# One more step of lag in the last attention of a two-layer kernel: another order of rotation, normalisation and projections

### What does this kernel compute?

```python
def _L1_attn_ref(x, q_kernel, k_kernel, v_kernel, out_kernel):
    H, HK, D = (16, 4, 128)
    ...
    def rotate_half(x):
        x1, x2 = jnp.split(x, 2, axis=-1)
        return jnp.concatenate([-x2, x1], axis=-1)
    def apply_rope(u, sin, cos):
        return u * cos[None, :, None, :] + rotate_half(u) * sin[None, :, None, :]
    q = jnp.dot(x, q_kernel).reshape(b, t, H, D)
    k = jnp.dot(x, k_kernel).reshape(b, t, HK, D)
    v = jnp.dot(x, v_kernel).reshape(b, t, HK, D)
    q = apply_rope(q, sin, cos)
    k = apply_rope(k, sin, cos)
    ...
    scores = jnp.einsum('bnqhd,bnkhd->bnhqk', qb, kw).astype(jnp.float32) * scale
    scores = jnp.where(mask[None, :, None], scores, jnp.float32(-1e+30))
    probs = jax.nn.softmax(scores, axis=-1).astype(v.dtype)
    ob = jnp.einsum('bnhqk,bnkhd->bnqhd', probs, vw)
    out = ob.reshape(b, t, H * D)
    return jnp.dot(out, out_kernel)
...
x = x + _L1_attn_ref(_layernorm(x, axis=-1), ...)
x = x + _L1_ffn_ref(_layernorm(x, axis=-1), ...)
```

### What was edited?

PE, ACT and DVE keep the same operations and the same tiles for them; their order in the streams and some of their waits are new.

- Projections go by the list `PROJ5`, and `STEP5` says which belong to which step: the first batch's keys, first queries and values in step 0, in that order; the second batch's keys with the queries of unit 2 and its values with those of unit 3. Before, they stood ahead of the queries of unit 4.
- PE: the transposed probabilities and the value product are those of unit `s-3` and the output product is that of unit `s-4`, one step later than before. In a step the transposes come first, then the projection, the scores, the output product and the value product.
- DVE: the rotation stands ahead of the normalisation of unit `s-2`. The softmax of a unit waits also until the probabilities two units back, in the same buffer, have been transposed.
- ACT: the exponential in step `s` is that of unit `s-2` (before: `s-1`), between the copy of the transposed probabilities of unit `s-3` and the copy of its value product. Key and value copies move with their projections.

```diff
--- before.py
+++ after.py
@@ -54,9 +54,14 @@
 SW = (0, 1, 3, 4)
 
 
-def rope_at(u):
-
-    return u + u // NKV + 1
+PROJ5 = [("k", 0), ("q", 0), ("v", 0), ("q", 1), ("q", 2), ("k", 1), ("q", 3), ("v", 1)] + [("q", u) for u in range(4, 8)]
+ROPE5 = [m for m in PROJ5 if m[0] != "v"]
+STEP5 = {0: [0, 1, 2], 1: [3], 2: [4, 5], 3: [6, 7], 4: [8], 5: [9], 6: [10], 7: [11]}
+
+
+def rope_at(kind, i):
+
+    return ROPE5.index((kind, i))
 
 
 def column(e):
@@ -653,21 +658,25 @@
                 act.wait_ge(in_gu[c], 16 * (turn + 1))
                 gate_up_high(step, (c + 1) % 2, gu1[c], 2 * CW)
 
-            for s in range(B * NKV + 2):
-                b, c = divmod(s, NKV)
-                if s < B * NKV and c == 0:
-                    act.wait_ge(p5_done, 6 * b + 2)
-                    nc.scalar.activation(V5[:, b].rearrange("p g d -> p (g d)"), ps[1][:], ACT.Copy).then_inc(v5_ready, 1)
-                u = s - 1
-                if 0 <= u < B * NKV:
-                    if u % NKV == 0:
-                        turned5(rope_at(u) - 1, KT5[:, u // NKV])
-                    turned5(rope_at(u), QT5[u % 2][:])
-                if 0 <= s - 2:
-                    act.wait_ge(pT5_done, s - 1)
+            def values5(b):
+                act.wait_ge(p5_done, PROJ5.index(("v", b)) + 1)
+                nc.scalar.activation(V5[:, b].rearrange("p g d -> p (g d)"), ps[PROJ5.index(("v", b)) % 2][:],
+                                     ACT.Copy).then_inc(v5_ready, 1)
+
+            for s in range(B * NKV + 3):
+                if s == 1:
+                    turned5(rope_at("k", 0), KT5[:, 0])
+                if 0 <= s - 1 < B * NKV:
+                    turned5(rope_at("q", s - 1), QT5[(s - 1) % 2][:])
+                if s == 1:
+                    values5(0)
+                if 0 <= s - 3:
+                    act.wait_ge(pT5_done, s - 2)
                     nc.scalar.activation(PT5[:].rearrange("p h t -> p (h t)"), ps[3][:], ACT.Copy).then_inc(pT5_ready, 1)
-                    act.wait_ge(o5_done, s - 1)
-                    nc.scalar.activation(OT5[:].rearrange("p h t -> p (h t)"), ps[5][:], ACT.Copy).then_inc(o5_ready, 1)
+                if s == 3:
+                    turned5(rope_at("k", 1), KT5[:, 1])
+                    values5(1)
+                u = s - 2
                 if 0 <= u < B * NKV:
                     act.wait_ge(soft5, u + 1)
                     for h in range(GH):
@@ -675,6 +684,9 @@
                                                     bias=nmax5[:, 1, u * GH + h:u * GH + h + 1],
                                                     accum_out=sum5[:, 0, u * GH + h:u * GH + h + 1])
                     last.then_inc(exp5, 1)
+                if 0 <= s - 3:
+                    act.wait_ge(o5_done, s - 2)
+                    nc.scalar.activation(OT5[:].rearrange("p h t -> p (h t)"), ps[5][:], ACT.Copy).then_inc(o5_ready, 1)
 
                 if s == B * NKV - 3:
                     act.wait_ge(in_sh, 32)
@@ -1083,21 +1095,21 @@
                 nc.vector.tensor_tensor(rope[:, r % 2], rc[:, r % 2], rs[:, r % 2], ALU.add).then_inc(rope_ready, 1)
 
             for s in range(B * NKV + 2):
-                b, c = divmod(s, NKV)
-                if s - 2 >= 0:
-                    u = s - 2
+                for m in STEP5.get(s, ()):
+                    if PROJ5[m] in ROPE5:
+                        rotate(ROPE5.index(PROJ5[m]), m)
+                u = s - 2
+                if 0 <= u:
                     dve.wait_ge(exp5, u + 1)
                     then(nc.vector.reciprocal(sum5[:, 1, u * GH:(u + 1) * GH], sum5[:, 0, u * GH:(u + 1) * GH]))
                     nc.vector.tensor_tensor(P5[:, u % 2], P5[:, u % 2],
                                             sum5[:, 1, u * GH:(u + 1) * GH].unsqueeze(2).broadcast_to([P, GH, P]),
                                             ALU.mult).then_inc(norm5, 1)
-                if s < B * NKV:
-                    if c == 0:
-                        rotate(rope_at(s) - 1, 6 * b)
-                    rotate(rope_at(s), 6 * b + 2 + c)
-                if 1 <= s <= B * NKV:
-                    u = s - 1
+                u = s - 1
+                if 0 <= u < B * NKV:
                     dve.wait_ge(s5_done, u + 1)
+                    if u >= 2:
+                        dve.wait_ge(pT5_done, u - 1)
                     then(nc.vector.scalar_tensor_tensor(
                         out=P5[:, u % 2], in0=ps[4][:].rearrange("p (h k) -> p h k", h=GH), scalar=SCALE,
                         in1=causal.unsqueeze(1).broadcast_to([P, GH, P]), op0=ALU.mult, op1=ALU.add))
@@ -1505,15 +1517,19 @@
             turn(xn, 5, PAUSES[4])
             pe.wait_ge(in_kv5, 16)
 
-            def project5(m, weights):
+            def project5(m):
+                kind, i = PROJ5[m]
                 if m >= 2:
 
-                    b, c = divmod(m - 2, 6)
-                    if c == 1:
-                        pe.wait_ge(v5_ready, b + 1)
+                    if PROJ5[m - 2][0] == "v":
+                        pe.wait_ge(v5_ready, PROJ5[m - 2][1] + 1)
                     else:
-                        pe.wait_ge(rope_mul, b * (NKV + 1) + (c if c == 0 else c - 1) + 1)
-                over_tokens(ps[m % 2][:], m // 6, weights).then_inc(p5_done, 1)
+                        pe.wait_ge(rope_mul, rope_at(*PROJ5[m - 2]) + 1)
+                if kind == "q":
+                    weights = wq5[:, :, i % NKV * GW:(i % NKV + 1) * GW]
+                else:
+                    weights = wkv5[:, :, 0:GW] if kind == "k" else wkv5[:, :, GW:2 * GW]
+                over_tokens(ps[m % 2][:], i // NKV if kind == "q" else i, weights).then_inc(p5_done, 1)
 
             def turn5(r):
                 pe.wait_ge(rope_ready, r + 1)
@@ -1523,21 +1539,36 @@
                     last = tr(ps[2][:, h * P:(h + 1) * P], rope[:, r % 2, h, :], ident)
                 last.then_inc(t5_done, 1)
 
-            for s in range(B * NKV + 3):
-                b, c = divmod(s, NKV)
-                if s < B * NKV:
-                    if c == 0:
-                        project5(6 * b, wkv5[:, :, 0:GW])
-                        project5(6 * b + 1, wkv5[:, :, GW:2 * GW])
-                    if s == 0:
-                        pe.wait_ge(in_w5, 32)
-                    project5(6 * b + 2 + c, wq5[:, :, c * GW:(c + 1) * GW])
+            for s in range(B * NKV + 4):
+                if s == 1:
+                    turn5(rope_at("k", 0))
                 u = s - 1
                 if 0 <= u < B * NKV:
-                    if u % NKV == 0:
-                        turn5(rope_at(u) - 1)
-                    turn5(rope_at(u))
+                    turn5(rope_at("q", u))
                 u = s - 3
+                if 0 <= u < B * NKV:
+                    pe.wait_ge(norm5, u + 1)
+                    if u:
+                        pe.wait_ge(pT5_ready, u)
+                    for h in range(GH):
+                        last = tr(ps[3][:, h * P:(h + 1) * P], P5[:, u % 2, h, :], ident)
+                    last.then_inc(pT5_done, 1)
+                for m in STEP5.get(s, ()):
+                    if m == 1:
+                        pe.wait_ge(in_w5, 32)
+                    project5(m)
+                if s == 3:
+                    turn5(rope_at("k", 1))
+                u = s - 1
+                if 0 <= u < B * NKV:
+                    pe.wait_ge(t5_ready, rope_at("q", u) + 1)
+                    if u:
+                        pe.wait_ge(soft5, u)
+                    for h in range(GH):
+                        last = mm(ps[4][:, h * P:(h + 1) * P], QT5[u % 2][:, h, :], KT5[:, u // NKV, u % NKV, :],
+                                  start=True, stop=True)
+                    last.then_inc(s5_done, 1)
+                u = s - 4
                 if 0 <= u:
                     pe.wait_ge(o5_ready, u + 1)
                     for h in range(GH):
@@ -1545,24 +1576,7 @@
                                   start=(u % NKV == 0 and h == 0), stop=(u % NKV == NKV - 1 and h == GH - 1))
                     if u % NKV == NKV - 1:
                         last.then_inc(proj_done, 1)
-                u = s - 2
-                if 0 <= u < B * NKV:
-                    pe.wait_ge(norm5, u + 1)
-                    if u:
-                        pe.wait_ge(pT5_ready, u)
-                    for h in range(GH):
-                        last = tr(ps[3][:, h * P:(h + 1) * P], P5[:, u % 2, h, :], ident)
-                    last.then_inc(pT5_done, 1)
-                u = s - 1
-                if 0 <= u < B * NKV:
-                    pe.wait_ge(t5_ready, rope_at(u) + 1)
-                    if u:
-                        pe.wait_ge(soft5, u)
-                    for h in range(GH):
-                        last = mm(ps[4][:, h * P:(h + 1) * P], QT5[u % 2][:, h, :], KT5[:, u // NKV, u % NKV, :],
-                                  start=True, stop=True)
-                    last.then_inc(s5_done, 1)
-                u = s - 2
```

(1 more changed line is left out.)

### What did one profiled run look like?

The page is one execution under the profiler, slowest core; times in us unless marked ns, Lnnn a source line. Parts: engine busy times, 40 slices in busy tenths (PEclk is TensorE's granted clock), DMA queues, the critical chain, the costliest instruction groups (busy, mean ns, idle before and its releaser), DMA issues.

```text
span 735.0 us, 10181 instructions
## 1 busy us (share of the span) xinstructions
PE 683.1 (93%) x3474; PEld 515.3 (70%) x3474; DVE 539.7 (73%) x827; ACT 298.1 (41%) x559; POOL 334.6 (46%) x211
## 2 busy tenths in 40 slices
PE   7969899999999999999999989899888878999997
PEld 4565856758667586765865668778645657999997
DVE  3899879797897969979799743466566746666664
ACT  1633324507154270634605041165134543555552
POOL 0483393857939487593854011142100202544540
PEclk9989999999999999999999999899999999999999
DMA  9500000000000000000423260600700011354400
GB/s 320 208 0 2 1 14 2 1 0 15 1 0 0 0 14 0 0 0 0 155 78 126 92 294 1 285 1 0 283 18 0 1 40 42 135 175 150 148 21 14
DMA packets 12078, 48.49 MB, mean 66 GB/s; under 512 B 1808, under 2 KB 2064, under 8 KB 10768
## 3 DMA queue, kind: packets, MB, share of 16 engines
q1 hardware_dynamic: 10896, 46.34, 17.0%
q10 hardware_dynamic: 1152, 1.77, 0.7%
HBM read 47.84 MB, written 0.26 MB: 65 GB/s over the span
## 4 chain that ended last, share of the span: by engine, by line
PE 72%; DVE 16%; issue 4%; ACT 4%; POOL 2%; DMA 1%; DVEq 0%; SPq 0%; ACTq 0%; POOLq 0%
PE ps L1286 13%; PE ps L1265 8%; PE ps L1247 6%; PE ps L1463 6%; PE ps L1465 5%; PE ps L1464 5%; PE ps L1278 4%; PE ps L1279 4%; PE ps L1280 3%; PE ps L1401 2%; PE ps L1232 2%; PE ps L1446 2%; PE ps L1367 2%; PE ps L1269 2%; ACT P L674 2%
## 5 line engine op out<-in xcount | busy, mean ns | idle before, releaser
L406 POOL TENSOR_TENSOR psums<-psums,S 128x512 f32<-128x512 f32 x104 | 148.9, 1432 | 9.1
L1286 PE MATMUL ps<-S,V 128*128 128x512 f32 x256 | 128.9, 595 | 1.4 <-ACT S L528 1.4
L834 DVE SCALAR_TENSOR_TENSOR S<-ps,krstd,maskT 128x512 f32<-128x512 f32 x128 | 93.5, 741 | 28.5 <-POOL krstd L385 28.2
L824 DVE TENSOR_TENSOR M<-M,S 128x512 f32<-128x512 f32 x112 | 104.6, 934 | 0.4
L1278 PE MATMUL ps<-QH,KH 128*128 (+1 forms) x128 | 97.0, 758 | 2.0 <-DVE S L834 2.0
L1265 PE MATMUL ps<-wkv,ctxT 128*128 128x128 f32 x512 | 85.9, 296 | 0.2 <-ACT K L510 0.2
L414 POOL TENSOR_TENSOR KL<-K,KH 128x512 fp32r<-128x512 f32 x32 | 49.0, 1534 | 80.1 <-ACT K L510 80.1
L860 DVE TENSOR_TENSOR S<-S,ps 128x512 f32<-128x512 f32 x128 | 77.3, 682 | 11.0 <-PE ps L1299 11.0
L465 POOL TENSOR_TENSOR guL<-gu,guH 128x1408 fp32r<-128x1408 f32 x16 | 51.4, 3214 | 66.7 <-ACT guH L650 66.7
L528 ACT ACTIVATE S<-S 128x512 f32<-128x512 f32 x128 | 71.4, 622 | 7.4 <-DVE S L860 7.4
L1265 PEld LDWEIGHTS ps<-wkv,ctxT 128*128 128x128 f32 x512 | 68.3, 194 | 1.5 <-ACT K L510 1.0
(11 more groups left out here) (242 smaller groups left out, 1405.4 us busy)
## 6 DMA issues: line engine op xcount, KB each, us to landing
gu<-in_gu SPq DMA_DIRECT2D x16, 704.0 KB, 4.3
w<-in_w SPq DMA_DIRECT2D x1, 4608.0 KB, 13.6
dn<-in_down SPq DMA_DIRECT2D x12, 384.0 KB, 3.2
ctxT<-in_ctxT SPq DMA_DIRECT2D x8, 512.0 KB, 13.3
wo<-in_wo SPq DMA_DIRECT2D x2, 2048.0 KB, 10.8
d<-in_d SPq DMA_DIRECT2D x1, 2304.0 KB, 19.5
wq<-in_wq SPq DMA_DIRECT2D x4, 512.0 KB, 10.7
wsw<-in_wsw SPq DMA_DIRECT2D x1, 2048.0 KB, 7.6
```

Source lines behind the costliest of these rows:

```text
L406: nc.gpsimd.tensor_tensor(psums[b][:], S[:, 0, :] if j == 1 else psums[b][:], S[:, j, :], ALU.add).then_inc(psum_step, 1)
L824: nc.vector.tensor_tensor(M[:], S[:, 0, :] if j == 1 else M[:], S[:, j, :], ALU.max).then_inc(max_step, 1)
L834: nc.vector.scalar_tensor_tensor(out=S[:, j, :].rearrange("p (h q) -> p h q", h=GH), in0=SC[j % 3][:].rearrange("p (h q) -> p h q", h=GH), ...
L1286: last = mm(PO[:], V[b][:, j, :], S[:, j, :], start=(j == 0), stop=(j == NT - 1))
```

### How long did it take before?

| what | value |
|---|---|
| measured time, median of three runs | 737.43 us (737.23 to 738.99) |
| span of the profiled execution | 735.0 us |
| the profiled execution's own time | only the span is recorded |
| last attention, from its first projection to the first addition to the residual | 529.44 to 604.97 us of the span |
| PE busy, whole span | 683.1 us (93%) |
| DVE busy, whole span | 539.7 us (73%) |
| ACT busy, whole span | 298.1 us (41%) |
| POOL busy, whole span | 334.6 us (46%) |

### What happened to the run time?

Faster: a run takes 0.97% less time than it did.

The changed kernel took 730.0 us (median of four runs, 729.84 to 731.7) against 737.33 us before (the median of four runs, one more than the three of the table above); the ratio is 0.9903, with a 95% interval of 0.9887 to 0.9919. Timed once more on another chip the ratio was 0.9886 (0.9848 to 0.9924). It is faster by 7.3 us, about 1%, inside the predicted range and 1.6 us above the predicted time.

A forecast was written before the change was run, and what follows sets the result against it. The last attention was taken as bound by a loop through DVE and ACT holding the exponential. Gains of 8.4, about 2 and about 1 us, less about 2, left 9 us: 728.4 us, between 724.5 and 733.

The forecast's parts named there:

- the right wait: Last attention: DVE waits for the exponential in all 8 units, 14.3 us together; the rotation is put in that place.
- the right new limit: Last attention: with the exponential off the path, PE's own order becomes the limit; the stage of 66 stays above PE's 63.7 busy us.
- letting TensorE go on meanwhile: Last attention: the step of lag lets PE project and multiply while DVE rotates.
- 1.4 us for each of six units: Middle of the last attention: six units give back about 1.4 us each, 8.4 us.
- 7.64 us from one unit's masked scores to the next: Last attention, 565.06 to 572.70 us: pace of the loop through DVE and ACT, with the 1.65 us exponential in it.
- the spread of keys and values: Last attention: about 2 us of the second batch's key and value step leave the path.
- earlier first scores: Start of the last attention: the first scores come about 1 us earlier.
- What the end gave back: End of the last attention: last exponential behind a copy waiting for PE, one more unit's products left; about 2 us lost.
- The work behind the attention: After the last attention: this work should move up unchanged.
- The way to a slower time: Last attention: ACT's exponential behind transposed probabilities closes a longer loop, 8.5 us per unit, 741 us; slower had chance 0.04.

### Why was the prediction right, and where its terms were off?

**The main cause.** A gain of 9 us was forecast, to 728.4 us, and 7.3 us were measured, 730.0 us. The kernel is faster because the step of lag and the rotation ahead of the normalisation, together, take the exponential off the path in the middle of the attention. From the masking of unit 3's scores to that of unit 7's, the chain before holds the exponential in each of the four units, 1.65 to 1.66 us each; the chain after holds it in none, and the stretch fell from 30.4 to 23.6 us. For two units PE's own order now sets the pace, 6.07 us a unit; behind them VectorE's rotation is on the path again.

Neither half does it alone. With the rotation ahead in the kernel before the time was 747.6 us, 1.6% slower than before: VectorE no longer waited for the exponential (3.4 us instead of 14.3), but TensorE needed the normalised probabilities in the same step and waited 13.1 us for them. With the lag and the new order but normalisation first, and keys and values in their old place, it was 740.9 us, 0.6% slower. With only the rotation's place undone it was 735.3 us, no longer clearly faster than before, and VectorE waited for the exponential in all 8 units, 19.9 us. The prediction named the right wait, and the right new limit for part of the stage. It gave the lag only the part of letting TensorE go on meanwhile; that the rotation's move turns into a loss without it was not seen.

**What the middle gave, and what of it was luck.** The forecast was 1.4 us for each of six units, 8.4 us; measured were 6.8 us in four units. Beside the exponential (three of its four places are shown), the chain before holds two things in these four units that the forecast didn't allow for (start us, duration us, what):

```profile
568.36 0.49 ACT KT L647
...
568.98 0.63 PE ps L1523 x4
...
574.36 1.66 ACT P L674 x8
...
578.24 3.20 DVE rope L1083
...
583.00 1.66 ACT P L674 x8
...
586.89 2.82 DVE rope L1083
...
591.27 1.66 ACT P L674 x8
```

The first two lines are the second batch's keys. They stood in the very unit from which the prediction read its 7.64 us from one unit's masked scores to the next, with 1.26 us in all, so an ordinary unit took about 6.4; the spread moved them ahead of this stretch. The two lines of the rotation are additions that met GpSimd's splits of weights; such an addition takes 0.69 us otherwise. In the changed kernel they met the splits later and lost less:

```profile
575.86 2.06 DVE rope L1095
...
582.60 1.25 DVE rope L1095
```

That is 4.6 us beyond the usual length before and 1.9 after. As an estimate, then, 2.7 of the 6.8 us come from shorter meetings with GpSimd, which the prediction didn't mention, 1.3 from the keys, and 2.9 are left for the loop itself: 0.7 us a unit, half of the forecast. The exponential left the path as said, but other work took more than half of its place there. The wait was right, the price of a unit was read from a unit that wasn't ordinary, and that the total came out near the forecast is in part luck. No run held the meetings apart from the new order.

**What the start gave.** About 2 us for the spread of keys and values and 1 us for earlier first scores were forecast. The stretch up to unit 3 fell by only 0.3 us in the traces, 35.6 to 35.3, but each holds work at the low clock. An estimate takes that out: in the changed kernel 1.7 us in the first three projections (7.11 us against 5.42 at full clock) and 1.7 us in two later ones (5.13 against 3.44); in the kernel before 1.6 us in scores, value product and projection (1.52 + 1.71 + 1.91 us on its chain against 0.89 + 0.92 + 1.73 at full clock in the run with the rotation alone moved). So 34.0 us became 31.9, a gain of 2.1 where 3 was forecast. The first scores didn't bring 1 us: VectorE rotated the next unit's queries ahead of the first masking, which started 2.2 us after the scores did (540.36 to 542.56 us).

**The spread itself gave nothing that can be seen.** 2 us were forecast for it. With the second batch's keys and values put back the kernel took 731.2 us, with an interval that overlaps the changed kernel's, and at full clock the two stages are alike, 66.7 and 66.6 us: up to unit 3 the run without the spread is 1.4 us shorter (30.5 against 31.9), behind it 1.4 us longer (25.0 against 23.6). Part of the reason was shown: on ScalarE the exponential of unit 1 stood behind the copies of those keys and values. Moved ahead of them, the stage at full clock was 65.0 us by the same estimate, 1.7 us shorter.

**What the end gave back.** Forecast was 2 us, measured 1.6: from unit 7's masking to the first addition to the residual 9.5 us became 11.1. Three output products were left behind it (590.74, 594.28 and 597.82 us) where there had been two, and the last exponential started 0.7 us after its row maxima were ready (590.33 to 591.06 us), behind a copy of transposed probabilities.

**The sum.** 6.8 + 2.1 - 1.6 = 7.3 us at full clock, the difference of the medians, against a forecast of 9. That it meets the difference of the medians so closely is in part chance, since the low clock of the runs without a trace isn't known. The stretches of low clock explain why the pair of traces shows 5.5 us in the stage instead: those in the changed kernel fell on TensorE's path, and the kernel before had one at 587 us while VectorE was the one waited for.

**The work behind the attention** moved up unchanged, as forecast: from the first product of the next block's hidden values to the end of the span it was 117.0 us in both traces (617.99 to 735.0, 612.86 to 729.9).

**The way to a slower time** that was named, 741 us by a loop through the transposed probabilities on ScalarE, didn't close. Such loops are real, but they closed where one half of the change was missing.

### What carries over to other kernels?

A reorder in one engine's stream and a step of lag in another's can each be a loss and together a gain: ask, for every wait that a move takes away, which engine needs the moved work's result next, and whether it needs it in the same step. Read the pace of a loop from a unit that holds nothing else: the one read here held 1.26 us of another batch's keys. A new order also moves the meetings with engines that it doesn't touch; here they became 2.7 us shorter, which nobody had planned. And an earlier arrival isn't a gain until the work behind it has been looked at: with the exponential moved ahead the stage was shorter by 1.7 us at full clock, and the router behind it lost 2.84 us to a meeting with GpSimd.

### What did the runs show of the hardware?

A VectorE instruction with two SBUF tiles as inputs that starts during a GpSimd split does its work when the split has ended. In the run with the exponential ahead a comparison of 128x64 elements ran from 608.94 to 612.01 us, GpSimd's split from 608.77 to 611.92 us. In the kernel before a rotation's addition of 128x512 elements ran from 578.24 to 581.44 us and the split from 577.46 to 580.90 us; it ended 0.54 us behind the split, and such an addition takes 0.69 us alone. It shows as a long instruction, not as a wait. In the changed kernel two multiplications that read PSUM during such a split took 0.75 us together (581.82 us), as they did without one. The Trainium skill, page "SBUF — State Buffer", section "Who interferes with whom", says that a VectorE instruction with two SBUF inputs contends with a GpSimd instruction that reads SBUF, and that the contention is an exclusive lock; these traces agree, 3.07 us against 0.23.

TensorE's granted clock fell to about 0.5, its lower level, while it had work: in both traces of the changed kernel within the first three projections (0.52 from 530.7 to 534.0 us), after TensorE had been idle for 1.4 us, had made the transposes of the tokens in 0.7 us and had waited 0.8 us for their copy. The run with keys and values back issued the same instructions behind the same wait and was granted 1.00 there. The edits of the runs don't touch that place, and three projections took 7.11 us in the one case and 5.42 in the other; so a stage can be 1.7 us longer in one trace than in another without a cause in the edit, and stages are best compared at equal clock.
